# A band mask written into two of eight score banks by ScalarE instead of TensorE

**Trace summary.** The page is one execution under the profiler, slowest core; times in us unless marked ns, Lnnn a source line. Parts: engine busy times, 40 slices in busy tenths (PEclk is TensorE's granted clock), DMA queues, the critical chain, the costliest instruction groups (busy, mean ns, idle before and its releaser), DMA issues.

```text
span 306.5 us, 9641 instructions
## 1 busy us (share of the span) xinstructions
PE 276.6 (90%) x3869; PEld 186.8 (61%) x3869; DVE 272.6 (89%) x489; ACT 221.3 (72%) x428; POOL 192.1 (63%) x158
## 2 busy tenths in 40 slices
PE   6838896799999999999999999999999999689874
PEld 2324454666686668665776577666866676576731
DVE  5598997899989988999899998999898889999774
ACT  4721469578896997699787988698969876556751
POOL 8800696569466894779567956887668944454120
PEclk9975699999999999999999999999999999999999
DMA  4776516733663176605761376337621654000312
GB/s 131 185 142 44 154 15 93 161 80 26 151 96 80 15 131 124 152 0 53 200 110 58 28 182 90 120 23 140 114 73 12 84 101 88 2 2 0 105 72 103
DMA packets 148549, 27.12 MB, mean 88 GB/s; under 512 B 135569, under 2 KB 139797, under 8 KB 148505
## 3 DMA queue, kind: packets, MB, share of 16 engines
q1 hardware_dynamic: 147640, 25.98, 43.9%
q10 hardware_dynamic: 864, 0.53, 0.8%
HBM read 13.91 MB, written 4.19 MB: 59 GB/s over the span
## 4 chain that ended last, share of the span: by engine, by line
PE 60%; DVE 20%; issue 5%; ACT 5%; POOL 4%; SPq 3%; DMA 2%; POOLq 0%; ACTq 0%; DVEq 0%
PE ps_o L1212 11%; PE ps_s L1167 10%; PE ps_m L1231 7%; PE ps_t L1192 6%; PE ps_m L1244 6%; DVE v_diag L856 4%; PE ps_m L1142 4%; PE ps_m L1133 4%; PE ps_m L1125 4%; PE ps_s L1177 3%; PE ps_s L1159 3%; DVE pt L877 2%; ACT att L682 2%; SPq L398 2%; DVE row_max L862 2%
## 5 line engine op out<-in xcount | busy, mean ns | idle before, releaser
L507 POOL TENSOR_TENSOR probs<-probs,inv_sum 128x1024 f32<-128x1024 f32 x32 | 61.2, 1912 | 30.4 <-DVE inv_sum L873 30.4
L1212 PEld LDWEIGHTS ps_o<-pt,v_diag 128*128 128x128 f16 x1488 | 49.7, 98 | 32.2 <-issue 20.7
L856 DVE TENSOR_SCALAR v_diag<-v_parts,batch_of_row 128x2048 f16<-128x2048 f16 x57 | 62.9, 1129 | 0.0
L1167 PEld LDWEIGHTS ps_s<-k_diag,q_diag 128*128 128x128 f16 x1536 | 56.1, 100 | 9.9 <-issue 2.2
L1212 PE MATMUL ps_o<-pt,v_diag 128*128 128x64 f16 x1488 | 53.6, 193 | 8.0 <-DVE pt L877 4.1
L1167 PE MATMUL ps_s<-k_diag,q_diag 128*128 128x64 f16 x1536 | 57.7, 196 | 0.0
L663 ACT ACTIVATE probs<-ps_s 128x512 f32<-128x512 f32 x64 | 38.2, 596 | 23.2 <-PE ps_s L1177 23.0
L682 ACT ACTIVATE att<-ps_o 32x256 f32<-32x256 f32 x124 | 46.1, 371 | 11.7 <-PE ps_o L1212 10.6
L862 DVE TENSOR_REDUCE row_max<-ps_s 128x16 bf16<-128x512 f32 x64 | 43.1, 673 | 6.9 <-PE ps_s L1167 6.9
L501 POOL TENSOR_TENSOR half_sum<-probs 128x512 f32<-128x512 f32 x32 | 42.7, 1334 | 4.1 <-ACT probs L663 4.0
L877 DVE TENSOR_TENSOR pt<-ps_t,pt 128x512 f16<-128x512 f32 x62 | 41.3, 666 | 0.0
(11 more groups left out here) (134 smaller groups left out, 445.1 us busy)
## 6 DMA issues: line engine op xcount, KB each, us to landing
x_sb<-in_x SPq DMA_DIRECT2D x8, 512.0 KB, 4.0
c_sb<-in_ctx SPq DMA_DIRECT2D x8, 512.0 KB, 4.0
xr_sb<-in_x SPq DMA_DIRECT2D x8, 512.0 KB, 3.9
q_diag<-q_parts SPq DMA_DIRECT2D x120, 32.0 KB, 2.5
k_diag<-k_parts SPq DMA_DIRECT2D x28, 128.0 KB, 2.4
result<-x SPq DMA_DIRECT2D x14, 256.0 KB, 2.5
x<-in_L_ffn_qweight SPq DMA_DIRECT2D x4, 256.0 KB, 4.5
k_diag<-k_parts ACTq DMA_DIRECT2D x4, 128.0 KB, 3.7
```

What stands on the lines that cost most here:

```text
L507: pool.tensor_tensor(src, src, inv_sum[:, o % 2, :].unsqueeze(2).broadcast_to([P, CELLS, KB]), ALU.mult).then_inc(normed, 1)
L856: op = dve.tensor_scalar(v_diag[:, :, blocks, :, b, :], src, batch_of_row[:, b:b + 1], None, ALU.mult)
L1167: last = pe.matmul(bank[:, cell:cell + 2 * KB].rearrange("p (b w) -> p b w", b=2), q_diag[:, k // 2, (pr * 2 + qp) * NU // 4 + blk % (NU / ...
L1212: last = pe.matmul(value_banks(at, q // 2)[:, q % 2, cell:cell + 64], v_diag[:, vp, 4 * q + j, half * HH:(half + 1) * HH, :, :] .rearrange ...
```

**Starting point.**

| | before |
|---|---|
| median of three runs | 308.57 us |
| profiled execution: its own time | 308.39 us |
| its span | 306.5 us |
| TensorE products busy | 276.6 us (90%) |
| VectorE busy | 272.6 us (89%) |
| ScalarE busy | 221.3 us (72%) |
| GpSimd busy | 192.1 us (63%) |
| chain that ended last, by engine | PE 60%, DVE 20%, issue 5%, ACT 5%, POOL 4% |

**Task.**

```python
x = x + xattn(_layernorm(x), ctx)          # x, ctx: (32, 64, 512)
x = x + ffn(_layernorm(x))                 # 512 x 512 int4 weights, dequantised

def xattn(x, cond):                        # B, C, T; heads 8, window 16
    q, k, v = Wq @ x + bq, Wk @ cond + bk, Wv @ cond + bv
    idx = arange(T)[:, None] + arange(16)[None, :]        # on k, v padded by 8 left, 7 right
    dots = einsum('bhdt,bhdtw->bhtw', qh, k_win) * hd ** -0.5
    attn = softmax(dots, axis=-1)
    return Wo @ einsum('bhtw,bhdtw->bhdt', attn, v_win) + bo
```

**Change tried.** ScalarE gets a copy of `window`, scaled by -1 and broadcast, into the score bank: of slot 2 behind the exponentials of slot 2 (the bank then holds the scores of slot 4), and of slot 6 in slot 7 (the bank then holds the scores of slot 0 of the next step). For these banks TensorE leaves its mask product out and waits for the copy instead of the exponentials; its score products add to what the copy wrote.

```diff
+FILLED = (2, 6)
...
+        windowed = sem("windowed")
...
+            def window_bank(at, k):
+
+                act.wait_ge(exped, at.after(8, k))
+                act.activation(ps_s[k % S_BANKS][:, :].rearrange("p (c w) -> p c w", w=KB),
+                               window[:, :].unsqueeze(1).broadcast_to([P, 16, KB]),
+                               ACT.Copy, scale=-1.0).then_inc(windowed, 1)
...
                     if cur and s == 7 and at.k + 2 < STEPS:
                         norm_x(at.shift(2))
+                    if nxt and s == 7:
+                        window_bank(at, 6)
...
                     for st, q in lagged(s, TURN_LAG, cur, done, at):
                         main_of_probs(st, q)
+                    if cur and s == 2:
+                        window_bank(at, 2)
...
-                if k >= S_BANKS:
-                    pe.wait_ge(exped, at.after(8, k - S_BANKS))
-                elif at.k > 0:
-                    pe.wait_ge(exped, at.shift(-1).after(8, LAST_ON_BANK[k]))
-                pe.matmul(bank[:, :].rearrange("p (c w) -> p c w", w=KB), minus_ident[:, :],
-                          window[:, :].unsqueeze(1).broadcast_to([P, 16, KB]),
-                          start=True, stop=False, skip_group_check=True)
+                freed, held = (at, k - S_BANKS) if k >= S_BANKS else (at.shift(-1), LAST_ON_BANK[k])
+                if freed.k >= 0 and held in FILLED:
+                    pe.wait_ge(windowed, freed.after(len(FILLED), FILLED.index(held)))
+                else:
+                    if freed.k >= 0:
+                        pe.wait_ge(exped, freed.after(8, held))
+                    pe.matmul(bank[:, :].rearrange("p (c w) -> p c w", w=KB), minus_ident[:, :],
+                              window[:, :].unsqueeze(1).broadcast_to([P, 16, KB]),
+                              start=True, stop=False, skip_group_check=True)
```

**Estimate beforehand.** TensorE was taken to bound the middle of the run. Bank 4 gives 8 x 0.21 = 1.7 us, bank 0 near 0, VectorE may take back a part; about 1.3 us is left: 307.3 us, from 306.2 to 308.5 us.

**Outcome.** About level: a run takes 0.25% less time than it did.

| | before | after |
|---|---|---|
| median of 12 runs | 308.48 us (308.10 to 309.31) | 307.52 us (307.07 to 309.07) |
| ratio, 95% interval | | 0.9975 (0.9965 to 0.9985) |
| span of the profiled execution | 306.5 us | 305.6 us |
| mask products, copies of ScalarE | 64, 0 | 49, 15 |

The kernel is 0.25% faster by the ratio of the runs; the medians alone differ by 0.31%. Lines of the page of the kernel after: busy time by engine, the chain by engine, and the group of the mask products (busy time, mean ns of one, idle time before it and what ended it).

A forecast was written before the change was run, and what follows sets the result against it.

The forecast's parts named there:

- A gain of over 0.3%: Whole run: faster by over 0.3%, given a chance of 0.62.
- one within 0.3%: Whole run: time within 0.3% of the kernel before, given a chance of 0.30.
- One product costs TensorE 0.21 us: Mask products on TensorE: recorded with 0.38 us, but the score products start 0.21 us later, so each costs 0.21 us.
- ScalarE's copies are free: Behind slots 2 and 6: copies of about 0.6 us fall into idle 1.99 and 1.25 us and delay nothing.
- Ahead of slot 4 TensorE is followed by TensorE: Bank 4, eight steps: TensorE follows TensorE for several slots, so 0.21 us each is kept, 1.7 us in all.
- Ahead of slot 0 the product lies in the shadow of ScalarE's take-out: Bank 0, seven steps: next value products start when ScalarE's take-out ends, so TensorE waits; gain near 0.

The follow-up runs named there:

- the two with one fill: Kernel before with ScalarE's copy replacing the mask product ahead of only one slot: slot 4 alone 308.44 us, slot 0 alone 308.07 us.
- the shorter list with its fill: Kernel before without ScalarE's 32-bit copy of the second half of the queries, with the mask copy ahead of slot 4 alone: 308.25 us, ratio 0.9991.
- one of them has both fills: Kernel after, with ScalarE taking out the first half of the keys ahead of the second half of the queries in slot 4: 314.98 us, ratio 1.0210.

**Why the prediction was right in its time and wrong in its place.**

**The time.** 307.3 us was forecast, between 306.2 and 308.5, and 307.52 us was measured. A gain of over 0.3% was held to be likelier than one within 0.3%; the measured gain is 0.25%, so the size was somewhat too large. That the time came out is luck: the forecast put 1.7 us on the bank of slot 4, which brought nothing, and near 0 on the bank of slot 0, which brought about 1 us in the middle of the run.

**One product costs TensorE 0.21 us: right.** In each step of the middle the kernel after wins 0.21 us, the copy ahead of slot 0 alone wins 0.19 to 0.20 us, and the copy ahead of slot 4 alone wins 0.22 us per step once ScalarE's list is shorter (below).

**ScalarE's copies are free: right in the middle of the run.** They last 0.61 us, take 0.50 us of idle time and end 1.2 us (ahead of slot 0) and 3.5 us (ahead of slot 4) before the score products. In the first step it didn't hold: there the copy behind slot 6 moved the take-out of the attention from 52.05 to 52.58 us, in a stretch where TensorE had waited 2.08 us for a key transfer in the kernel before.

**Ahead of slot 4 TensorE is followed by TensorE, so 0.21 us is kept in each of eight steps: this step failed.** With the copy ahead of slot 4 alone the kernel took 308.44 us against 308.40 us, and the steps stayed 32.67 us apart. ScalarE works without a gap from the first query take-out to the first key take-out (two query take-outs in two parts each, exponentials, attention, probabilities and the keys: from 195.98 to 202.06 us in one step of the kernel before), and TensorE's key product needs the end of that list. Before, TensorE got there at the same moment as the list ended and the trace has no wait; with 0.21 us taken from TensorE it waits 0.18 us. With a 0.57 us piece of that list left out (the 32-bit copy of the second queries), the same copy ahead of slot 4 brought the steps from 32.64 to 32.42 us apart. A chain of waits that shows only TensorE hid a second chain of equal length.

**Ahead of slot 0 the product lies in the shadow of ScalarE's take-out, so nothing is won: this step failed too.** The next value products, those of slot 0, do start no sooner, as forecast (2.58 us after those of slot 7 before, 2.57 after). But TensorE's own list was not all that followed the scores: VectorE's row maximum of slot 0 waited 0.17 us for them. With the copy ahead of slot 0 alone the kernel took 308.07 us against 308.40 us (ratio 0.9982, 0.9970 to 0.9995), with four of six steps 32.46 or 32.47 us apart.

**The main cause of the measured 0.25%** is therefore the mask product removed ahead of slot 0, through the row maximum. VectorE's next product (the spread-out values, `v_diag`) ends 0.21 us sooner (3.62 us after the value products of slot 7, not 3.83), GpSimd's small product (`shift`, for the normalisation), which lasts until that one has ended, ends 0.21 us sooner (3.66, not 3.87), ScalarE normalises its rows sooner, and TensorE's transposes lose their wait of 0.24 us. From GpSimd's end to the value products of slot 1 it is 2.11 us before and after, and also in a kernel that keeps all mask products and has the scores of slot 0 ahead of four transposes: there VectorE's product ended at 3.54 us, but it held up the GpSimd instruction ahead of the small one, GpSimd ended at 3.85 us and nothing was won. Five steps at 0.21 us are 1.04 us, against a fall of the median of 0.96 us. The links are shown by traces; no run moved the row maximum alone and gained.

**Not settled.** The five steps are not the whole difference. In the two profiled executions 0.52 us more are won by the start of step 2, and 0.63 us are lost in the last step; they nearly cancel. The first part begins at slot 0 of step 1: TensorE waits 0.45 us for a key transfer there and not 2.08 us, and the exponentials come 0.92 us sooner. Of this 0.20 us are lost by slot 1, and 0.20 us at slot 0 of step 2, where VectorE's product came 0.43 us into GpSimd's previous instruction and stretched it to 1.21 us (0.69 us before), so that the small product ended 4.07 us after the value products of slot 7 and not 3.87. Why the key transfer landed sooner stays open; the mean granted clock from 30 to 40 us was 0.74 and not 0.67, which can be a part of it. The loss in the last step goes with TensorE's clock (below). And the copy ahead of slot 0 alone, which has nearly all the gain of the steps in the middle, gave 0.33 us over the whole run and not 0.96: it was 0.12 us ahead of the kernel before at the start of step 2 and not 0.52, and one of its steps lost its gain (32.71 us, GpSimd's previous instruction stretched to 1.26 us). With the copy ahead of slot 4 alone the start of step 2 came 0.28 us later than before. Why the start-up differs so is not shown.

**What to carry to other kernels.**

When a row shows no wait, that doesn't say that there is slack: ask which other list ends at that moment, by adding up the other engine's gapless work back to its last wait. For every piece that is to get shorter, go through all of its readers, not only the one on the chain; here the reader off the chain, with an idle time of 0.17 us in front of it, carried the gain of the steps in the middle. Sooner is not always better: a VectorE product that began 0.49 us after GpSimd's instruction let the gain through, and one that began 0.43 us after it took it back. And two savings in one engine's list need not add up: test each alone.

**What the runs showed of the hardware.**

A VectorE product can hold up GpSimd. GpSimd's product of 128 x 2 numbers, 0.19 us at its shortest, lasted 0.71 us beside VectorE's `v_diag` product of 128 x 2048 numbers in 16 bits, and ended 0.04 us behind it (0.04 to 0.06 us in the other steps). The Trainium skill (SBUF — State Buffer, section "Who interferes with whom") says that the two engines share a pair of ports, that a tensor_scalar of VectorE in a mode that uses both can take it, and that the other engine then blocks fully; the trace agrees with 0.71 us instead of 0.19.
TensorE's clock can fall in the last step. Windows of the kernel after, then of the kernel before (busy us of PE, PEld, DVE, ACT, POOL, then the granted clock):

```profile
259.00:262.00 3.00, 2.23 (x53) 2.02 (x53) 3.00 (x3) 2.32 (x6) 2.59 (x2) 1.00 0.00 0
262.00:265.00 3.00, 1.71 (x28) 1.52 (x29) 3.00 (x5) 0.99 (x3) 0.08 (x1) 0.82 0.00 0
265.00:268.00 3.00, 3.00 (x52) 2.58 (x50) 2.34 (x6) 0.94 (x2) 1.79 (x1) 0.62 0.02 5
```

```profile
262.00:265.00 3.00, 1.15 (x31) 0.92 (x30) 3.00 (x4) 2.26 (x6) 1.28 (x1) 1.00 0.00 0
```

In both, TensorE had idle time there, waiting for VectorE (2.06 us in one piece after, 1.85 before); in the kernel after the clock then went to the lower of its two levels, 1.2 GHz, from 264 to 267 us (0.50 granted), and the lead over the kernel before shrank from 1.56 to 0.93 us. Four of the nine profiles have this fall, the kernel after, the two with one fill and the shorter list with its fill, and they lose 0.46 to 0.69 us against the kernel before in the last step. The four others beside the kernel before don't have it and lose nothing there; one of them has both fills. With one profile of each kernel it stays open whether the fills bring the fall on. A low mean clock alone is not tied to them: of 23 runs of the kernel before, 9 have a mean granted clock of 0.961 to 0.967 and a median of 308.85 us, 14 have 0.970 to 0.972 and 308.3 us. Among the 12 runs of the kernel after, the 7 with 0.964 to 0.967 have a median of 307.63 us, the 5 with 0.969 to 0.972 one of 307.29 us. At the higher mean clock the two kernels are thus 1.0 us apart: the gain isn't one of the clock.
